# A chunked delta rule whose full-width products are split over the four column groups of TensorE's array

### What does this kernel compute?

```python
u = attn @ vc
w = attn @ kbc
S0 = jnp.zeros((b, h, dk, dv), q.dtype)

def step(S, x):
    qi, ki, ui, wi = x
    a_loc = jnp.einsum('bhcd,bhed->bhce', qi, ki) * incl_lower
    ui = ui - wi @ S
    oi = qi @ S + a_loc @ ui
    S = S + jnp.einsum('bhcd,bhcv->bhdv', ki, ui)
    return (S, oi)
S, o = jax.lax.scan(step, S0, xs)
```

### What was edited?

Three products that used all 128 columns of the array are each written as four products of 32 columns. The product u is made for one chunk's 32 columns of `bd` at a time. The product of q with the state takes 32 columns of the state, one head, at a time. The state's own sum takes, from the second chunk on, only the four diagonal 32x32 blocks instead of the whole 128x128; the first chunk writes the whole tile as before. Shapes of the results, waits and masks stay.

```diff
@@ values(i)
                     for h in range(MH):
                         cols = group_of(h)
-                        pe.matmul(ps_t[b][:, U_AT, cols], bd[s][:, b * MH + h, :], b_tok[:, b, 1, cols], start=True, stop=True)
+                        for c in range(NC):
+                            pe.matmul(ps_t[b][group_of(c), U_AT, cols], bd[s][:, b * MH + h, group_of(c)], b_tok[:, b, 1, cols],
+                                      start=True, stop=True, tile_position=(0, c * CH))
@@ chunk(i, c)
                 for b in range(B):
-                    pe.matmul(ps_o[:, 0, b, rows], state[:, b, :], q[:, b, chunk_of(i, c)], start=c == 0 and b == 0, stop=False)
+                    for h in range(MH):
+                        pe.matmul(ps_o[group_of(h), 0, b, rows], state[:, b, group_of(h)], q[:, b, chunk_of(i, c)],
+                                  start=c == 0 and b == 0, stop=False, tile_position=(0, h * MD))
                 for b in range(B):
                     pe.wait_ge(ui_made, BEGUN + B * n + b + 1)
-                    pe.matmul(ps_s[b][:, 0, :], k_tok[s][rows, b, :], ui[s][rows, b, :], start=n == 0, stop=True, skip_group_check=True,
-                              tile_position=(c * CH, 0)).then_inc(s_done, 1)
+                    if n == 0:
+                        last = pe.matmul(ps_s[b][:, 0, :], k_tok[s][rows, b, :], ui[s][rows, b, :], start=True, stop=True,
+                                         tile_position=(c * CH, 0))
+                    else:
+                        for h in range(MH):
+                            cols = group_of(h)
+                            last = pe.matmul(ps_s[b][cols, 0, cols], k_tok[s][rows, b, cols], ui[s][rows, b, cols], start=False,
+                                             stop=True, skip_group_check=True, tile_position=(c * CH, h * MD))
+                    last.then_inc(s_done, 1)
```

### What did one profiled run look like?

How to read it: one execution, slowest core, us unless ns; L and a number is a source line. 1 busy time by engine, 2 the same in 40 slices (tenths; PEclk the granted TensorE clock), 3 DMA queues, 4 the chain that set the end, 5 groups by cost and what they waited for, 6 DMA issues and landing times. The chain is left out here.

```text
span 3170.9 us, 36532 instructions
## 1 busy us (share of the span) xinstructions
PE 2538.9 (80%) x10939; PEld 1398.2 (44%) x10939; DVE 2051.6 (65%) x2698; ACT 954.7 (30%) x1501; POOL 1465.3 (46%) x858
## 2 busy tenths in 40 slices
PE   6439999999999999999999966855999797854172
PEld 5214444444444444444444444323888643323072
DVE  3478887888879987878878823463222374875234
ACT  3214444344434443344334312221111001421052
POOL 1035778777777777777777531013800000000403
PEclk9859999999999999999999967986555598875596
DMA  1100000000000000000000021004100000000412
GB/s 55 29 7 1 1 1 2 1 1 1 1 1 17 17 1 1 1 1 1 2 1 0 9 83 40 0 0 90 28 20 21 5 0 8 0 0 0 123 47 70
DMA packets 105863, 54.40 MB, mean 17 GB/s; under 512 B 49457, under 2 KB 100335, under 8 KB 105711
## 3 DMA queue, kind: packets, MB, share of 16 engines
q1 hardware_dynamic: 103663, 48.26, 5.7%
q0 software_dynamic: 2048, 4.20, 0.4%
HBM read 27.12 MB, written 20.97 MB: 15 GB/s over the span
## 5 line engine op out<-in xcount | busy, mean ns | idle before, releaser
L781 DVE TENSOR_REDUCE attention_heads_m_parts<-attention_heads_ps_mp 128x2 f32<-128x1024 f32 x512 | 624.4, 1219 | 253.9 <-PE attention_heads_ps_mp L613 251.0
L730 ACT ACTIVATE attention_heads_probs<-attention_heads_ps_s 128x1024 f32<-128x1024 f32 x512 | 524.4, 1025 | 820.6 <-PE attention_heads_ps_s L631 815.0
L642 PE MATMUL attention_heads_ps_o<-attention_heads_probs,attention_heads_v 128*64 128x512 f32 x2048 | 509.0, 619 | 0.0
L630 PE MATMUL attention_heads_ps_s<-attention_heads_qhh,attention_heads_khl 128*128 128x512 f32 x1024 | 463.6, 453 | 0.5 <-ACT attention_heads_probs L730 0.5
L631 PE MATMUL attention_heads_ps_s<-attention_heads_qlm,attention_heads_kh 128*128 128x512 f32 x1024 | 411.2, 402 | 0.0
L888 POOL TENSOR_TENSOR attention_heads_sum_p<-attention_heads_sum_p,attention_heads_probs 128x1024 f32<-128x1024 f32 x128 | 355.7, 2779 | 13.0 <-ACT attention_heads_probs L730 1.0
L613 PE MATMUL attention_heads_ps_mp<-attention_heads_khl,attention_heads_qhh 64*128 64x512 f32 x512 | 259.9, 508 | 80.7 <-DVE attention_heads_m_parts L781 78.9
L902 POOL TENSOR_TENSOR attention_heads_pool_tmp<-attention_heads_o_n,keep_o 128x1280 f32<-128x1280 f32 x58 | 137.7, 2374 | 333.8 <-DVE attention_heads_o_n L814 333.8
L796 DVE TENSOR_TENSOR attention_heads_sum_d<-attention_heads_sum_d,attention_heads_probs 128x1024 f32<-128x1024 f32 x128 | 287.1, 2243 | 1.6
L613 PEld LDWEIGHTS attention_heads_ps_mp<-attention_heads_khl,attention_heads_qhh 64*128 64x128 f32 x512 | 95.5, 187 | 419.8 <-DVE attention_heads_m_parts L781 297.1
L630 PEld LDWEIGHTS attention_heads_ps_s<-attention_heads_qhh,attention_heads_khl 128*128 128x128 f32 x1024 | 194.1, 190 | 152.9 <-issue 101.0
(11 more groups left out here) (350 smaller groups left out, 3996.3 us busy)
## 6 DMA issues: line engine op xcount, KB each, us to landing
zo_dram<-big SPq DMA_DIRECT2D x8, 640.0 KB, 3.2
attention_output_zo_in<-zo_dram SPq DMA_DIRECT2D x16, 320.0 KB, 2.9
attention_heads_qlm<-attention_heads_m_rows SPq DMA_DIRECT2D x256, 0.5 KB
xs_dram<-route_tokens_zeros SPq DMA_DIRECT2D x1, 2560.0 KB
experts_x_in<-xs_dram SPq DMA_DIRECT2D x40, 64.0 KB, 1.8
ys_dram<-experts_y SPq DMA_DIRECT2D x40, 64.0 KB, 1.6
memory_attention_x_in<-L_attn_out_dram SPq DMA_DIRECT2D x16, 128.0 KB, 2.1
x_dram<-attention_inputs_x_n SPq DMA_DIRECT2D x16, 128.0 KB, 1.8
```

The costliest lines, as they stand in the source:

```text
L630: pe.matmul(ps_s[:, t % 2, a, :], khl[head.s][:, keys], qhh[:, block(qb)], start=True, stop=False)
L642: last = pe.matmul(ps_o[a * DH:(a + 1) * DH, :], v[head.s][:, 2 * j + a, :], probs[:, j, a, :], start=j == 0, stop=j == STEPS - 1)
L730: act.activation(probs[:, j], ps_s[:, t % 2], ACT.Exp).then_inc(exp_done, 1)
L781: dve.tensor_reduce(m_parts[:, q, 2 * half:2 * half + 2], ps_mp[:], AX.X, ALU.max).then_inc(mp_free, 1)
```

### What were the times without the change?

| what | value |
|---|---|
| median of 3 runs | 3166.97 us |
| time of the profiled execution | 3172.62 us |
| its span | 3170.9 us |
| TensorE busy | 2538.9 us (80%) |
| VectorE busy | 2051.6 us (65%) |
| products of w and the state (L1641), first and last start | 2207.4 and 2515.3 us |
| from 2300 to 2350 us: TensorE busy | 50.00 of 50.00 us |
| the same: VectorE busy | 13.79 us |
| the same: ScalarE busy, GpSimd busy | 5.71 us, 2.21 us |
| the same: granted clock of TensorE | 0.50 |

### What was expected?

TensorE's queue was taken as the bound at clock 0.50. The q and state's products give 45 us, u 0 to 2 us a tile, so 45 to 77 us, less some 5 us; 53 us taken, 3114 us predicted, range 3070 to 3140.

### Faster or slower?

Faster: a run takes 5.1% less time than it did.

The changed kernel took 3010.04 us (median of 4 runs, 3004.28 to 3011.09), the kernel before 3169.07 us (4 runs, 3162.84 to 3182.43); the ratio is 0.9489, with a 95% interval of 0.9456 to 0.9522.

What follows compares the result with a forecast made beforehand.

Steps and rivals of the forecast that it cites:

- TensorE's queue set the pace: Where the change acts, TensorE is always busy at clock 0.50, so time saved there is nearly all saved at the end.
- the 5 us that were taken off for it: In the chunk after `expand` VectorE comes last, which was to take some 5 us off the gain.
- a small instruction costs up to 0.054 us: Split products: 0.054 us per 32-column instruction, read from L1631 and L1641 as an upper bound because its moving side is wider.
- a saving between 0 and 2 us a tile: Split u product: nothing won at 0.054 us each (3.5 against 3.55 us), up to about 2 us if moving side decides.
- forecast at 0.86 us: State's product: 16 small instructions take 0.86 us, where the full-width product took 1.15 us until the next began.
- 45 to 77 us had been forecast: Whole gain: 45 us from the q and state's products, plus 0 to 2 us a tile from u.
- the q product would start 0.3 us sooner: Product with q, starting 1.00 us after L1641: no wait for a free array, so it follows some 0.3 us sooner.
- as much as was forecast for the q and state splits together: Product with q and state's product: about 0.7 us a chunk saved, 45 us in all.
- the clock is a given: TensorE where the change acts: granted clock stated as 0.50, with no term for a change in it.
- small products might not run side by side, for 3320 us: Rival: 16 small products cost 16 times 0.22 us, 2.4 us more a chunk, about 3320 us; slower by over 0.3%: 0.06.

### Why the direction was right and the size a third

**The outcome.** The delta rule went from 307.9 to 152.9 us (from the first to the last start of the product of w and the state), by two causes. The split products are much shorter at an unchanged clock, and TensorE's granted clock rose from 0.52 to 0.88 in that stage. The second is shown by itself: with the full-width u product kept, only streaming 128 moving columns instead of 32 for the same weight loads, the clock went to 0.81 and the stage to 230.6 us, 77.3 us less, though more was computed. The first is seen in whole tiles at 1.2 GHz. One took 20.17 us before, 17.47 us with u alone split, 17.78 us with the q product alone and 17.40 us with the state's product alone: 2.7, 2.4 and 2.8 us less. All three leave 12.3 us by that sum, and an estimate from stretches of the changed kernel at 1.2 GHz gives about 12.3 us too; over the 15.75 tiles of the stage that is 194 us, 114 us less than before. The two causes overlap, since a shorter product has less to gain from a faster clock: with the products counted first, 114 us are theirs and 41 us the clock's; with the clock first, at least 77 us are the clock's and at most 78 us theirs.

**That TensorE's queue set the pace: right.** It was busy for 50.00 of 50 us before, and the splits' savings reached the end. After them VectorE comes last once in a tile, where `expand` stands ahead of `ui`: TensorE waits up to 1.0 us there, 14.3 us in all, nearly three times the 5 us that were taken off for it.

**That a small instruction costs up to 0.054 us: the step that failed.** The price was read from the product that makes w, split already, 16 instructions with 128 moving columns, and called a bound; the u product was then given a saving between 0 and 2 us a tile. At 1.2 GHz the 64 instructions of u, with 32 moving columns, took 0.88 us, 0.014 us each, where the full-width 16 took 3.55 us: a factor of four, as many as there are column groups. The saving is 2.7 us a tile, outside the assumed range. The range was also too narrow by its own reading: a quarter of 0.054 us, for a quarter of the moving columns, is 0.9 us for the 64 instructions. So the 0.054 us followed the moving side and was no cost of loads or of issue. The 64 small loads hold as many columns as the 16 full ones, so that a fourth of the time means that they ran side by side. The Trainium skill, TensorEngine Tiling (Array Packing), Key Properties, says that different tiles can do LdWeights and Matmul in parallel; the trace agrees, for the loads too. The state's product, forecast at 0.86 us, took 0.46 us at the low clock. At that clock the three splits shorten the stage by some 114 us, where 45 to 77 us had been forecast.

**That the q product would start 0.3 us sooner: right in kind, too small.** Its first instructions begin together with the product of w, where they had begun 1.00 us after it. The Trainium skill, TensorEngine Tiling (Array Packing), Key Properties, also says that a change of tiling mode drains the TensorE; the 1.00 us, about as long as the four instructions of w ran (1.06 us), and the end of this delay once both were column-group products fit that. With this split alone the stage lost 46.1 us, 0.73 us a chunk (0.6 us of it at an unchanged clock); that is as much as was forecast for the q and state splits together.

**That the clock is a given: the step that was missing.** Every term was priced at 0.50, as if the change could not touch the clock. With u alone split the clock over the stage was 0.90 and the stage 123.1 us shorter; a tile was 17.47 us long where the clock was low and 10.72 us where it was high, so 6.8 of the 9.5 us gained in a tile came from the clock. With q alone or the state's product alone it was 0.57 and 0.55; with those two together and u at full width it was 0.74. No single product decides it, but u does the most. Why these streams differ in what clock they are granted is not shown; that more moving columns for the same loads raise it is. The Trainium skill, TensorE: Matmul & The Clock Gate, section What's actually happening, puts the high level down to a busy PE; here the profile's busy share was 100% at 0.50 and 87% at 0.90 (43.34 of 50 us), so that busy share is not a guide to the clock. The changed kernel kept its clock even with the warming products left out: the stage took 153.3 us.

**That small products might not run side by side, for 3320 us: wrong.** The state's 16 instructions of 32x32 ran in 0.46 us at the low clock, against 1.15 us for the full-width 4.

What stays open: the split between the two causes in the kernel as changed rests on an estimate, since no complete tile of it was seen at 1.2 GHz. And alone the three parts shorten the stage by 123, 46 and 46 us, 61 us more than together. At 1.2 GHz their savings in a tile do add up (7.9 us by the parts, about 7.9 us by the estimate), so the surplus lies in the clock's part: with u alone split it was some 80 us (123.1 less 2.7 us in each of 15.75 tiles), with all three some 41 us. The stages were read from one execution of each kernel; the medians of the times (100, 29 and 26 us less) have intervals too wide to decide.

### What carries over to other kernels?

Where a stage shows TensorE busy all the time at a granted clock of 0.50, look for products that load 128 columns of weights for few moving columns: here those of u did most to keep the clock low, and a forecast at a fixed clock leaves out 41 to 77 of the 155 us gained, or more. If the columns fall into groups of 32 with results of their own, write them as column-group products; for u the loads and products of the four groups ran side by side, four times as fast at the same clock. To see what the clock is worth before rewriting, let the same loads stream more columns: that alone gave 77 us here.

### What did the runs show that was not expected?

- A product with more moving columns made the kernel faster: 16 instructions a tile with 128 columns instead of 32 took the time from 3159.93 to 3092.18 us (ratio 0.9754, 0.9681 to 0.9827).
- At 2.4 GHz the 64 instructions of u began within 0.58 us, one every 9 ns; the full-width ones had taken 0.119 us each at that level (16 in 1.90 us, 2204.00 to 2205.90 us in the trace of the kernel before).
- Column-group products of different lines overlapped: the q product's instructions start at the same time, to 10 ns, as the first of the product of w (2315.78 us both), although the product of w comes first in the program.
